# Routed experts of a transformer block: gate and up projected with the weights stationary

**Profile.** The page is one execution under the profiler, slowest core; times in us unless marked ns, Lnnn a source line. Parts: engine busy times, 40 slices in busy tenths (PEclk is TensorE's granted clock), DMA queues, the critical chain, the costliest instruction groups (busy, mean ns, idle before and its releaser), DMA issues.

```text
span 1646.9 us, 28699 instructions
## 1 busy us (share of the span) xinstructions
PE 1321.6 (80%) x9786; PEld 969.6 (59%) x9786; DVE 1174.8 (71%) x2921; ACT 782.7 (48%) x1781; POOL 529.2 (32%) x711
## 2 busy tenths in 40 slices
PE   0166279999999999999999999999653368899960
PEld 0045157677777777777777777777543235555540
DVE  3188298798898898898898888887862677333323
ACT  1044145575675765775775775773321235233320
POOL 0711511233333332332342342332332460211116
PEclk9987589999999999999999999997756569999995
DMA  9032001101101101101101100000001244111114
GB/s 211 13 98 88 0 2 47 44 1 44 44 2 43 44 2 44 44 1 44 44 2 43 44 2 12 3 1 1 1 1 50 91 143 155 43 52 53 52 43 120
DMA packets 80124, 72.89 MB, mean 44 GB/s; under 512 B 15024, under 2 KB 69856, under 8 KB 79984
## 3 DMA queue, kind: packets, MB, share of 16 engines
q1 hardware_dynamic: 71792, 55.68, 11.5%
q0 software_dynamic: 4752, 11.93, 2.4%
q10 hardware_dynamic: 3440, 3.43, 1.0%
HBM read 45.21 MB, written 25.82 MB: 43 GB/s over the span
## 4 chain that ended last, share of the span: by engine, by line
PE 67%; DVE 13%; POOL 8%; issue 6%; ACT 2%; DMA 2%; ACTq 1%; SPq 0%; DVEq 0%; POOLq 0%
PE psum L717 9%; PE psum L819 8%; PE psum L718 8%; PE psum L719 8%; PE psum L737 7%; PE psum L796 6%; POOL arena L1590 5%; DVE arena L1836 4%; DVE arena L1839 4%; PE psum L728 3%; PE psum L729 3%; PE psum L910 2%; PE psum L1202 2%; PE psum L1204 2%; PE psum L1203 2%
## 5 line engine op out<-in xcount | busy, mean ns | idle before, releaser
L1590 POOL TENSOR_TENSOR arena<-arena 112x256 f32<-112x256 f32 (+8 forms) x512 | 379.8, 752 | 754.7 <-DVE arena L1833 529.8
L1250 ACT ACTIVATE arena<-psum 125x336 f32<-125x336 f32 (+12 forms) x833 | 382.2, 492 | 475.3 <-PE psum L737 217.9
L717 PE MATMUL psum<-arena 128*128 128x112 f16 (+8 forms) x1452 | 377.9, 281 | 51.8 <-DVE arena L1836 23.9
L718 PE MATMUL psum<-arena 128*128 128x112 f16 (+8 forms) x1452 | 373.8, 277 | 0.0
L719 PE MATMUL psum<-arena 128*128 128x112 f16 (+8 forms) x1452 | 372.4, 277 | 0.0
L737 PE MATMUL psum<-arena 112*125 112x112 f32 (+2 forms) x1136 | 192.2, 286 | 139.1 <-DVE arena L1833 82.1
L1839 DVE SCALAR_TENSOR_TENSOR arena<-arena 112x256 f32<-112x256 f32 (+7 forms) x315 | 228.9, 740 | 64.8 <-DMA arena<-routed_outputs,arena 34.1
L737 PEld LDWEIGHTS psum<-arena 112*125 112x125 f32 (+2 forms) x1136 | 157.7, 183 | 166.0 <-issue 88.0
L717 PEld LDWEIGHTS psum<-arena 128*128 128x128 f16 (+2 forms) x1452 | 171.1, 118 | 134.8 <-issue 76.8
L1836 DVE TENSOR_TENSOR arena<-psum,arena 112x512 f32<-112x512 f32 (+7 forms) x255 | 141.5, 558 | 123.4 <-ACT arena L1250 95.2
L819 PEld LDWEIGHTS psum<-arena 125*112 125x112 f32 x1536 | 181.5, 184 | 49.8 <-issue 35.1
(11 more groups left out here) (114 smaller groups left out, 1703.7 us busy)
## 6 DMA issues: line engine op xcount, KB each, us to landing
routed_rows<-arena SPq DMA_DIRECT2D x12, 1280.0 KB, 6.5
arena<-in_e_gate_dram SPq DMA_DIRECT2D x9, 512.0 KB, 3.9
arena<-in_e_up_dram SPq DMA_DIRECT2D x9, 512.0 KB, 4.9
arena<-in_e_down_dram SPq DMA_DIRECT2D x9, 512.0 KB, 6.5
arena<-in_ctx_dram SPq DMA_DIRECT2D x16, 281.2 KB
routed_outputs<-arena SPq DMA_DIRECT2D x35, 128.0 KB, 1.7
arena<-in_L_ffn_w_dram SPq DMA_DIRECT2D x4, 512.0 KB, 4.2
arena<-in_L_xattn_W_dram SPq DMA_DIRECT2D x4, 512.0 KB, 3.8
```

The costliest lines, as they stand in the source:

```text
L717: mm(o, lh[0], rh[0], start=first, stop=False)
L718: mm(o, lh[0], rh[1], start=False, stop=False)
L1250: return nc.scalar.activation(o, i, ACT.Copy, scale=scale)
L1590: return nc.gpsimd.tensor_tensor(o, a, b, op)
```

**Starting point.**

| what | value |
|---|---|
| median of three runs | 1642.97 us |
| the profiled execution, its own time | 1648.74 us |
| span of that execution in the trace | 1646.9 us |
| TensorE busy, of the span | 1321.6 us (80%) |
| VectorE busy | 1174.8 us (71%) |
| ScalarE busy | 782.7 us (48%) |
| routed blocks, 1500 to 1560 us: TensorE busy | 57.55 of 60 us, granted clock 1.00 |
| the same stretch: VectorE, ScalarE | 20.36 us, 20.17 us |
| after the blocks, 1600 to 1647 us: TensorE | 0 of 47 us |

**Computes.**

```python
def _expert(x, Wg, Wu, Wd):                       # I = 512 hidden values, H = 256
    return jax.nn.silu(x @ Wg.T) * (x @ Wu.T) @ Wd.T
shared = _expert(x, Wg_s, Wu_s, Wd_s)
probs = jax.nn.sigmoid(jnp.einsum('bsh,eh->bse', x, Wr) + rb)
scores, idx = jax.lax.top_k(probs, TOP_K)         # 2 of 8 routed experts
cw = (jax.nn.one_hot(idx, E_ROUTED, dtype=x.dtype) * scores[..., None]).sum(-2)
out = shared
for e in range(E_ROUTED):
    out = out + cw[..., e:e + 1] * _expert(x, Wg[e], Wu[e], Wd[e])
return out
```

**Patch.** The gate and up projections of a routed block take a 128x128 piece of the expert's weights as the stationary operand and the block's 128 tokens as the moving one. Twelve matmuls of 512 columns become 48 of 128 columns. The result has the hidden index on the partitions, four pieces side by side in one bank, so the product of silu(gate) and up needs no transposes, and its high and low parts are taken from SBUF and not from a transposed copy in PSUM. The base of the expert's weights is taken as one slice that starts at the register, and pieces are sliced from it; before, each piece had a slice of its own at register plus constant. On ScalarE the high part of block b now comes ahead of the silu of block b+1.

```diff
--- before.py
+++ after.py
@@ -575,7 +575,6 @@
         r_zt, r_zt_0 = a_ot, 2 * NB
         r_g, r_g_0 = a_wo, NB
         r_u, r_u_0 = b_t1, NB
-        r_ht, r_ht_0 = b_m, 2 * NB
         r_d, r_d_0 = b_t2, NB
         x_rstd, x_rstd_0 = a_xb, NB
         x_rl, x_rl_0 = b_xb, NB
@@ -1146,7 +1145,7 @@
                 size = n if size is None else size
                 if isinstance(e, int):
                     return W[:, e * WE + x:e * WE + x + size], W[:, e * WE + x + 1024:e * WE + x + 1024 + size]
-                return W[:, bass.ds(e + x, size)], W[:, bass.ds(e + (x + 1024), size)]
+                return e[:, x:x + size], e[:, x + 1024:x + 1024 + size]
 
             def gate_up(c):
                 tok = slice(c * CH, (c + 1) * CH)
@@ -1196,28 +1195,22 @@
             def project(b, which, full, free):
                 pe.wait_ge(*free)
                 zt_b = zbT[b % 2]
-                for k in range(2):
-                    hi, lo = wslice(at_block[b], which, k, EI)
-                    o = bank(which, 128, EI)
-                    mm(o, zt_b[:, k, :], hi, start=k == 0, stop=False)
-                    mm(o, zt_b[:, k, :], lo, start=False, stop=False)
-                    i = mm(o, zt_b[:, 2 + k, :], hi, start=False, stop=k == 1)
+                for m in range(4):
+                    o = bank(which, 128, BLK, m * BLK)
+                    for k in range(2):
+                        hi, lo = wslice(at_block[b], which, k, EI, m * 128, 128)
+                        mm(o, hi, zt_b[:, k, :], start=k == 0, stop=False)
+                        mm(o, hi, zt_b[:, 2 + k, :], start=False, stop=False)
+                        i = mm(o, lo, zt_b[:, k, :], start=False, stop=k == 1)
                 i.then_inc(full, 1)
 
             def gate(b):
                 pe.wait_ge(r_zc, r_zc_0 + b + 1)
-                at_block[b] = pe.value_load(wblk[0:1, b:b + 1], min_val=WE, max_val=NR * WE)
+                at_block[b] = W[:, bass.ds(pe.value_load(wblk[0:1, b:b + 1], min_val=WE, max_val=NR * WE), WE)]
                 project(b, 0, r_g, (r_si, r_si_0 + b) if b else (x_h, x_h_0 + NCH * 4))
 
             def up(b):
                 project(b, 1, r_u, (r_h, r_h_0 + b) if b else (x_h, x_h_0 + NCH * 4))
-
-            def turn_hidden(b):
-                pe.wait_ge(r_h, r_h_0 + b + 1)
-                pe.wait_ge(r_hl, r_hl_0 + b) if b else None
-                for m in range(4):
-                    i = nc.tensor.transpose(bank(2, 128, BLK, m * BLK), hb[b % 2][:, m * 128:(m + 1) * 128], identf)
-                i.then_inc(r_ht, 1)
 
             def expert_out(b):
                 pe.wait_ge(r_hl, r_hl_0 + b + 1)
@@ -1236,7 +1229,6 @@
             for b in range(NBLK):
                 if b + 1 < NBLK:
                     gate(b + 1)
-                turn_hidden(b)
                 if b + 1 < NBLK:
                     up(b + 1)
                 if b + 2 < NBLK:
@@ -1568,18 +1560,18 @@
                 nc.scalar.activation(sgb[b % 2], bank(0, 128, EI), ACT.Silu, scale=IWS).then_inc(r_si, 1)
 
             def hidden_high(b):
-                act.wait_ge(r_ht, r_ht_0 + b + 1)
+                act.wait_ge(r_h, r_h_0 + b + 1)
                 if b >= 2:
                     act.wait_ge(r_d, r_d_0 + b - 1)
-                copy(hbT[b % 2][0], bank(2, 128, EI).rearrange("p (k t) -> p k t", k=4)).then_inc(r_hh, 1)
+                copy(hbT[b % 2][0], hb[b % 2].rearrange("p (k t) -> p k t", k=4)).then_inc(r_hh, 1)
 
             keep_rows(0)
             silu(0)
             keep_rows(1)
             for b in range(NBLK):
+                hidden_high(b)
                 if b + 1 < NBLK:
                     silu(b + 1)
-                hidden_high(b)
                 if b + 2 < NBLK:
                     keep_rows(b + 2)
 
@@ -2685,13 +2677,11 @@
             def times(b):
                 dve.wait_ge(r_u, r_u_0 + b + 1)
                 dve.wait_ge(r_si, r_si_0 + b + 1)
-                if b >= 2:
-                    dve.wait_ge(r_ht, r_ht_0 + b - 1)
                 stt(hb[b % 2], bank(1, 128, EI), IWS, sgb[b % 2], ALU.mult, ALU.mult).then_inc(r_h, 1)
 
             def hidden_low(b):
                 dve.wait_ge(r_hh, r_hh_0 + b + 1)
-                tt(hbT[b % 2][1], bank(2, 128, EI).rearrange("p (k t) -> p k t", k=4), hbT[b % 2][0],
+                tt(hbT[b % 2][1], hb[b % 2].rearrange("p (k t) -> p k t", k=4), hbT[b % 2][0],
                    ALU.subtract).then_inc(r_hl, 1)
 
             def keep_out(b):
```

**Estimate beforehand.** TensorE was taken to bound the routed blocks; two dearer projections less the transposes, 1.4 - 0.44 = +0.96 us a block, made 34 us in 35 blocks, about 1676 us. Predicted: 1675 us, range 1624 to 1722 us.

**Effect.** The kernel now needs 2.1% more time.

The changed kernel takes 1678.47 us (median of four runs, 1674.85 to 1679.74) against 1644.64 us for the kernel before (1640.54 to 1646.43). The ratio is 1.0206, 95% interval 1.0179 to 1.0233: 34 us slower. The prediction said 1675 us.

A forecast was written before the change was run, and what follows sets the result against it.

The forecast's parts named there:

- The claim that TensorE bounds the routed blocks and each microsecond there counts 35 times: Routed blocks: TensorE sets the time, one block every 5.24 us, so any TensorE time per block counts 35 times.
- The array's own price of a projection in 24 small matmuls: Gate or up projection on the array alone: 0.057 us a matmul, 1.36 us against 1.30 us today.
- The sequencer's price of a group of three matmuls with two new addresses: Gate and up: 0.25 us a group, eight groups a projection, 2.0 us, 0.70 us more than today.
- The sum, +0.96 us a block: Routed block on TensorE: two projections' extra 1.4 us less 0.44 us of transposes, 34 us in 35 blocks.
- the 0.44 us of the transposes: Routed block on TensorE: removing the four f32 transposes saves 0.44 us a block.
- the shorter waits through ScalarE and VectorE: Routed block: waits through these engines get shorter but lie beside TensorE's path; no size given.
- The strongest way to the other side: Gate and up: one slice at the register lets the sequencer keep 0.057 us a matmul, 1632 us; chance of faster 0.36.
- the 11 us reckoned: Routed blocks, array alone: 0.44 - 2 x 0.06 = 0.32 us won a block, 11 us in all.

**Why the prediction was right.**

The change is slower because TensorE's sequencer, not the array, now sets the pace of gate and up. Which expert a block needs is known only at run time, so each 128x128 piece of weights needs its address made by a register instruction; the change raises these from 8 to 32 a block in gate and up, and each takes 0.125 us of the sequencer. With the weights of a fixed expert, and so constant addresses in gate and up, and nothing else changed, the new form took 1616.8 us against 1639.9 us for the kernel before on the same chip; with the addresses it takes 1678.5 us against 1644.6 us. With a third address for every three matmuls it took 1745.8 us.

Point by point:

- The claim that TensorE bounds the routed blocks and each microsecond there counts 35 times: right in the main. Block time rose from 5.09 to 6.05 us, and the blocks together grew by 32.8 us over 34 intervals, against 33.8 us measured (1678.47 - 1644.64). But the block before held 0.19 us in which TensorE waited for VectorE, which the claim leaves out.
- The array's own price of a projection in 24 small matmuls, forecast at 1.36 us from matmuls of 112 columns at fixed addresses: right. With constant addresses both projections took 2.69 us, 1.35 us each, against 1.30 us in the old form. The Trainium skill, page "TensorE: Matmul & The Clock Gate", section "Wait — 56ns, not 53.3ns?", states 55.6 ns from one 128-column matmul to the next at 2.4 GHz. The trace agrees: 0.056 us, at granted clock 1.00, with a weight load for each.
- The sequencer's price of a group of three matmuls with two new addresses, read as 0.25 us from a spot just behind a wait: right as a median (0.25 us). It was read from the right cause: at that spot the trace has the register instructions 0.124 us apart, as in the changed kernel. The mean is 0.263 us, since about one group in four comes late, by up to 0.17 us, so gate and up take 4.22 us and not 4.0.
- The sum, +0.96 us a block, came true as +1.02 us in the timelines, but only by two terms off that nearly cancelled, which is luck in the number. The projections cost 1.62 us more, not 1.4. And the block won more than the 0.44 us of the transposes: the prediction had put the shorter waits through ScalarE and VectorE beside the path, and that step missed. Before, the output of a block waited 0.19 us for VectorE's low part of the hidden values (each value is kept as an f16 high part, which ScalarE makes, and an f16 low part, which VectorE makes after it). With the transposes taken from the kernel before and the high part put ahead of the next silu on ScalarE, as in the changed kernel, it fell from 1639.9 to 1613.4 us, 26.5 us less where 0.44 us a block would have made 15.
- The strongest way to the other side, that slicing once at the register makes the addresses cheap, did not happen: both ways of slicing compile to the same instructions. Had addresses been free, the gain would have been larger than the 11 us reckoned: 23 us measured with constant addresses in gate and up, the missing terms being the same wait and a shorter step from the output to the next gate (1.48 us for 1.68).

What stays open: computing the addresses some matmuls earlier was not tried; as the register instructions come no closer than 0.124 us with one or with two weight loads between them, it is their count that would have to fall. How the 26.5 us divide between the missing transposes and the new order on ScalarE was not measured; the trace of the kernel before has the high part starting right behind the silu ahead of it (silu at 1500.73 us, 0.60 us long, high part at 1501.23), so the transposes alone may have been worth little. Open too is why some groups come late: it is the register instruction ahead of the group's first load that starts late (100 of 870 intervals, up to 0.295 us for 0.124), 0.2 us a block in all.

**What to carry to other kernels.**

Count the new register addresses beside the matmuls: with addresses known only at run time, a stream of matmuls needs 0.125 us of array time for each new address to hide it, a little more than two matmuls of 128 columns at full clock (2 x 0.056 us). When operands can be swapped, let the one with the constant address be the one that is cut into many pieces, or give each dynamic piece several matmuls in a row; here one address for three matmuls was free and two were not. And when work comes back to TensorE from another engine, look at when that engine ended before the next wait and follow its chain: here the 0.19 us wait for the low part was shown as "issue", and it went away in the run that both took out the transposes and moved the high part ahead of a silu.

**What the hardware showed that was not expected.**

A register instruction for an address costs TensorE's sequencer 0.125 us, more than two 128-column matmuls at full clock (0.056 us each), while reusing the register costs nothing visible. The trace gives such an instruction only 0.046 us of its own; the load that uses its address starts 0.095 us after it where it does not wait for the array, and the next register instruction 0.124 us after it. Groups of three matmuls took 0.17, 0.17, 0.25 and 0.38 us with none, one, two and three new addresses: the larger of the array's time and the addresses' time, not their sum. So the matmuls' own issue hardly adds to it. The Trainium skill, page "Advanced Engine Details and Errata", section "Sequencer Loop", describes control instructions as executed in microcode while engine instructions only get pushed into a queue; the trace agrees with that in kind, 0.125 us against nothing that shows.

The Trainium skill, page "TensorE: Matmul & The Clock Gate", section "Back-to-back issue gap", gives a sustained 81 ns for pairs of weight load and 128-column matmul. Here such pairs ran at 56 ns with constant addresses, 48 in 2.69 us (of these six in 0.34 us, from 1503.07 to 1503.41 us of that trace), at granted clock 1.00. The measurement decides.
